# Self attention in a perceiver layer: row sums from the exponential's accumulator instead of products with ones

### What does this kernel compute?

```python
q = _unit_norm(q); k = _unit_norm(k)          # then a rotation of every other head
logits = jnp.einsum('bshd,bthd->bhst', q, k) * q_gain[None, :, None, None]
logits = jnp.where(causal[None, None], logits, jnp.finfo(logits.dtype).min)
attn = jax.nn.softmax(logits, axis=-1)
y = jnp.einsum('bhst,bthd->bshd', attn, v).reshape(B, S, Dm)
return y @ w_out
```

### What does the change do?

The exponentials also write their row sums, per token and head, through the accumulator. DVE inverts these eight columns per group, POOL spreads each inverse over the 32 channels of its head (a tile of 128 tokens by two halves by 128 channels), and PE transposes the two blocks of 128 x 128 into the half bank in which the products of ones had put the sums. DVE then copies the values' half bank into `xnT` and multiplies it there by the transposed inverses. The 24 products of ones per group and the reciprocal over 256 columns are gone.

```diff
+            for g in range(HG):                                  # POOL
+                pool.wait_ge(s_inr, g + 1)
+                if g:
+                    pool.wait_ge(s_pv, g)
+                pool.tensor_tensor(s_wide.rearrange("p h (r d) -> p (h r) d", d=HD),
+                                   ones_f[:, :].unsqueeze(1).to_broadcast([P, TH * 4, HD]),
+                                   s_inv[:, g % 2].unsqueeze(2).to_broadcast([P, TH * 4, HD]), ALU.mult).then_inc(s_wd, 1)
...
                 dve.tensor_copy(s_probsT[:, 2], bank[PT_BANKS[2]].rearrange("p (r t) -> p r t", r=4)).then_inc(s_spd, 1)
+                dve.wait_ge(s_e, 8 * g + 8)
+                dve.reciprocal(s_inv[:, g % 2], s_sum[:, g % 2]).then_inc(s_inr, 1)
                 if g + 1 < HG:
                     row_max(2 * g + 3)
 
                 dve.wait_ge(s_pv, g + 1)
-                ch.step(dve.reciprocal(y_inv, bank[1][:, TOK:2 * TOK]))
-                dve.tensor_tensor(xnT[:, g, :], bank[1][:, 0:TOK], y_inv, ALU.mult).then_inc(s_yn, 1)
+                ch.step(dve.tensor_copy(xnT[:, g, :], bank[1][:, 0:TOK]))
+                dve.tensor_tensor(xnT[:, g, :], xnT[:, g, :], bank[1][:, TOK:2 * TOK], ALU.mult).then_inc(s_yn, 1)
...
                         act.activation(s_probs[:, b, r, cols], bank[2 + r][:, cols], ACT.Exp,
                                        bias=s_nmax[:, b, 4 * half + r:4 * half + r + 1],
-                                       scale=head_r[:, half, 4 * g + r:4 * g + r + 1]).then_inc(s_e, 1)
+                                       scale=head_r[:, half, 4 * g + r:4 * g + r + 1],
+                                       accum_out=s_sum[:, b, 4 * half + r:4 * half + r + 1]).then_inc(s_e, 1)
...
-                for at, left in ((0, lambda k, head: v_sb[:, k, head]), (TOK, lambda k, head: ones_f[:, :])):
-                    for dst, j, k in ((0, 2, 0), (P, 0, 0), (P, 1, 1)):
-                        for r in range(4):
-                            head = slice((4 * g + r) * HD, (4 * g + r + 1) * HD)
-                            last = pe.matmul(bank[1][r * HD:(r + 1) * HD, at + dst:at + dst + P], left(k, head),
-                                             s_probsT[:, j, r, :], start=(k == 0), stop=(j != 0))
+                for dst, j, k in ((0, 2, 0), (P, 0, 0), (P, 1, 1)):
+                    for r in range(4):
+                        head = slice((4 * g + r) * HD, (4 * g + r + 1) * HD)
+                        pe.matmul(bank[1][r * HD:(r + 1) * HD, dst:dst + P], v_sb[:, k, head],
+                                  s_probsT[:, j, r, :], start=(k == 0), stop=(j != 0))
+                pe.wait_ge(s_wd, g + 1)
+                for half in range(TH):
+                    last = pe.transpose(bank[1][:, TOK + half * P:TOK + (half + 1) * P], s_wide[:, half], ident[:, :])
                 last.then_inc(s_pv, 1)
```

More of the change, by code:

```diff
@@ L150, in perceiver @@
         s_probsT = carve([P, 3, 4, P])
-        y_inv = carve([P, TOK])
+        s_wide = carve([P, TH, P])
         carve = carver(RING * TEAM_W, END)
@@ L202, in perceiver @@
         s_max = sb("s_max", [P, 2, TH * 4])
+        s_sum = sb("s_sum", [P, 2, TH * 4])
+        s_inv = sb("s_inv", [P, 2, TH * 4])
         s_nmax = sb("s_nmax", [P, 2, TH * 4])
@@ L255, in perceiver @@
         s_rotk = sem("keys_rotated")
+        s_inr = sem("self_sums_inverted")
+        s_wd = sem("self_sums_spread")
         s_qkp = sem("qkT_in_psum")
```

### Where does the old version spend its time?

The page is one execution under the profiler, slowest core; times in us unless marked ns, Lnnn a source line. Parts: engine busy times, 40 slices in busy tenths (PEclk is TensorE's granted clock), DMA queues, the critical chain, the costliest instruction groups (busy, mean ns, idle before and its releaser), DMA issues.

```text
span 368.6 us, 9572 instructions
## 1 busy us (share of the span) xinstructions
PE 317.6 (86%) x3302; PEld 179.4 (49%) x3303; DVE 160.9 (44%) x447; ACT 119.4 (32%) x192; POOL 49.4 (13%) x99
## 2 busy tenths in 40 slices
PE   0499999889978488999999989999989999898474
PEld 0453544446753365545554644555544554454232
DVE  7742464963773752333333332433343333432203
ACT  1111201136650323443334333533344333443201
POOL 4000002200000323111211121111211121111100
PEclk9999999995898859999999999999999999999869
DMA  2799999600000005929797859989889898998901
GB/s 62 297 399 347 326 337 322 209 2 2 2 2 0 0 2 169 330 78 344 259 333 260 283 196 314 311 293 346 294 294 345 294 322 300 299 359 295 336 12 57
DMA packets 40767, 83.22 MB, mean 226 GB/s; under 512 B 5672, under 2 KB 14000, under 8 KB 40624
## 3 DMA queue, kind: packets, MB, share of 16 engines
q1 hardware_dynamic: 40336, 82.99, 67.4%
q10 hardware_dynamic: 416, 0.04, 0.1%
HBM read 82.49 MB, written 0.52 MB: 225 GB/s over the span
## 4 chain that ended last, share of the span: by engine, by line
PE 53%; SPq 22%; DVE 11%; issue 8%; ACT 3%; DMA 1%; POOLq 0%; POOL 0%; DVEq 0%; ACTq 0%
SPq L358 18%; PE psum L1127 11%; PE psum L1096 7%; PE psum L1152 7%; PE psum L1065 4%; PE psum L911 4%; PE psum L950 4%; PE psum L923 4%; SPq L348 3%; PE psum L1011 2%; PE psum L1035 2%; PE psum L902 1%; PE psum L1042 1%; DMA store<-n_L_ffn_down_proj_w_dram 1%; ACT store L826 1%
## 5 line engine op out<-in xcount | busy, mean ns | idle before, releaser
L1127 PE MATMUL psum<-store 128*32 128x384 f32 x896 | 80.4, 500 | 18.3 <-issue 10.5
L1127 PEld LDWEIGHTS psum<-store 128*32 128x32 f32 x896 | 27.7, 111 | 63.5 <-issue 63.5
L1096 PEld LDWEIGHTS psum<-store 128*128 128x128 bf16 x696 | 40.6, 99 | 19.5 <-issue 12.3
L1096 PE MATMUL psum<-store 128*128 128x128 bf16 x696 | 45.7, 222 | 1.2 <-DVE store L719 0.9
L1152 PE MATMUL psum<-store 128*32 128x256 f32 (+1 forms) x896 | 46.6, 387 | 0.0
L878 ACT ACTIVATE y_parts<-psum,w_slot 128x512 fp32r<-128x512 f32 x28 | 19.2, 687 | 68.4 <-PE psum L1152 68.4
L515 POOL TENSOR_TENSOR store<-store 128x256 f32<-128x256 bf16 x28 | 17.2, 616 | 157.5 <-PE psum L1136 156.9
L873 ACT ACT_TABLE_LOAD x28 | 35.9, 1283 | 7.4 <-issue 7.2
L1065 PE MATMUL psum<-y_parts,place_T 128*128 128x512 f32 x120 | 36.2, 424 | 1.7 <-DVE y_parts L756 1.7
L754 DVE TENSOR_SCALAR place_T<-psum 128x256 fp32r<-128x256 f32 x28 | 11.9, 425 | 51.5 <-PE psum L1152 51.5
L1152 PEld LDWEIGHTS psum<-store 128*32 128x32 f32 (+1 forms) x896 | 16.8, 107 | 26.5 <-issue 11.5
(11 more groups left out here) (209 smaller groups left out, 337.6 us busy)
## 6 DMA issues: line engine op xcount, KB each, us to landing
store<-n_L_ffn_gate_proj_w_dram SPq DMA_DIRECT2D x64, 384.0 KB, 4.4
store<-in_L_ffn_up_proj_w_dram SPq DMA_DIRECT2D x64, 384.0 KB, 4.8
store<-n_L_ffn_down_proj_w_dram SPq DMA_DIRECT2D x64, 256.0 KB, 4.8
store<-n_L_ffn_down_proj_w_dram SPq DMA_DIRECT2D x128, 64.0 KB, 4.7
store<-in_L_attn_w_qkv_dram SPq DMA_DIRECT2D x1, 3072.0 KB, 14.6
store<-in_ctx_dram SPq DMA_DIRECT2D x2, 1024.0 KB, 6.4
store<-in_L_attn_w_out_dram SPq DMA_DIRECT2D x1, 1024.0 KB, 16.9
x_sb<-in_x_dram SPq DMA_DIRECT2D x1, 512.0 KB, 4.3
```

The lines of the kernel that those rows point to most:

```text
L1096: last = pe.matmul(bank[3][:, c * P:(c + 1) * P], xparts[:, h, part, c, :], chosen_slots[:, h], start=(k == 0), stop=(k == 3 * TH - 1))
L1127: last = pe.matmul(bank[0][quarter, 0:2 * INTER], xs[:, c, quarter], w[:, :, c, :], start=(c == 0), stop=(c == DC - 1))
```

### How fast was the old version?

| what | value |
|---|---|
| median of 3 runs (lowest to highest) | 372.12 us (371.73 to 374.31) |
| the profiled execution, its own time | 371.09 us |
| its span in the trace | 368.6 us |
| PE busy | 317.6 us, 86% of the span |
| DVE busy | 160.9 us, 44% |
| ACT busy | 119.4 us, 32% |
| POOL busy | 49.4 us, 13% |
| chain that ended last, by engine | PE 53%, SPq 22%, DVE 11%, issue 8%, ACT 3% |
| products of L1035 (values and ones), busy time on PE | 4.1 us and 4.1 us, x96 each |
| DVE reciprocal of L677 | x4, 1758 ns each |
| granted clock of TensorE, 97.9 to 108.0 us | 1.00 |
| granted clock of TensorE, 111.95 to 117.2 us | 0.70 |

### What was expected?

TensorE's in-order queue was taken to mostly set the pace in the first three groups, the exposed chain in the last. From 372.12 us, 1.3 us off for the division and 0.1 for the products gave 370.7 us, range 369.0 to 372.6.

### Faster or slower?

The changed kernel took 372.91 us, median of 34 executions (369.33 to 376.13); the kernel before, measured beside it, 371.15 us (34 executions, 366.09 to 374.56). So it got slower by 1.8 us, 0.5%, where 370.7 us had been forecast.

What follows compares the result with a forecast made beforehand.

Steps and rivals of the forecast that it cites:

- The clock: Before the projection: TensorE idles less, which at a granted clock of 0.70 could add up to half a microsecond; not counted.
- The reads: On ACT, behind each exponential: an accumulator read delays the next exponential by 0.09 us, about 0.7 us for eight.
- In the middle groups: The reads' 0.7 us use up TensorE's gain from missing products, so the last exponentials end about where they did.
- The wide reciprocal goes and a copy comes: Last group's tail on DVE: 1.77 us removed, a 0.43 us copy added, division ready 1.3 us earlier.
- The second string: Behind the last copy: small reciprocal, POOL's spread, two transposes, handovers, some 1.4 us; about 0.65 us exposed past value products.
- The sum: At the projection: 1.3 us from the division, 0.1 from the products, nothing net from ACT, thus 1.4 us earlier.
- The rival that was named: Last three groups: reads cost 0.19 us each, ACT sets the pace, about 373.2 us; no chance of its own given.
- The start of the sum: Whole kernel before the change: 372.12 us, the time from which the forecast was reckoned.

Runs made afterwards that it cites:

- the last experiments: Changed kernel with five unread products of 256 columns in the last group's waits, 369.27 us; changed kernel once more, unaltered, 373.75 us; kernel before beside them, 370.75 us.

### Why was the prediction wrong?

The main cause: the change takes work from TensorE in a stage where it waits in turn for other engines, and it is then granted a lower clock; in the last group of the self attention the clock falls to half before the last value products and the projection. With five useless products put into those waits, the changed kernel took 369.27 us instead of 373.75 beside it; the time from the last group's exponentials to the first addition behind the projection fell from 13.96 to 11.83 us, and the average granted clock rose from 0.936 to 0.952. With the 96 removed products put back instead, and everything else of the change kept, the kernel took 371.31 us, 1.6 us less than the changed kernel and as much as the kernel before beside it (371.18), at an average clock of 0.949. So the other parts of the change, the accumulator's reads and the shorter division, about cancel in the whole time, and the removed products make the loss. (The intervals of the two ratios to the kernel before, 0.9975 to 1.0070 with the products and 1.0061 to 1.0120 without, just overlap; the clocks are what sets the two apart.) Below a mean clock of 0.94 lay 32 of the changed kernel's 48 listed executions, 12 of 48 of the kernel before, and none of the 22 with products put in.

The Trainium skill, "TensorE: Matmul & The Clock Gate", Part 1, says that a hardware block sets TensorE's clock, half or full, by how busy it has been of late. These traces agree: busy 1.09 and 1.12 of the two microseconds from 105 to 107 in the changed kernel, and the clock fell at 108.2 and 107.5; busy 1.84 of them with the five products, and it didn't fall. But idle time isn't always followed by a fall: in the kernel before with nothing but the accumulators added TensorE did nothing from 111 to 113 us, and the clock stayed full until 125.7.

Point by point:

- *The clock: TensorE idles less before the projection, which could gain up to half a microsecond; not counted.* This is the step that failed: a term put at nothing, and named only as a gain, was a loss. It looked at the idle time behind the value products alone, which did shrink (from 2.34 us to 0.97). The new idle time lies ahead of them: with the products of ones gone TensorE waited between 105 and 108.7 us for exponentials and then for ACT's copies, the value products took 1.51 us instead of 0.86, and the first eight instructions of the projection 5.32 us, where a full clock gave 3.71.
- *The reads cost 0.09 us each, 0.7 us for eight.* Right: eight exponentials went from 3.36 to 4.07 us. The Trainium skill, "ScalarE: Activation LUTs", section "What ACT_TABLE_LOAD costs", has ACTIVATE instructions that follow each other back to back overlap by about 93 ns. The trace agrees and shows the same overlap for the read between two of them: an exponential ends at 82.85 us, its read of 0.19 us starts at 82.76, and the next exponential starts at 82.85.
- *In the middle groups the reads use up what TensorE wins, so the last exponentials end about where they did.* Half wrong: the last group's exponentials started 0.15 us earlier (102.98 against 103.13), but they carry their own 0.7 us and ended 0.56 us later. That should have stood in the sum, as 0.6 us lost.
- *The wide reciprocal goes and a copy comes, 1.3 us won.* Right: 1.77 us were replaced by 0.43.
- *The second string stays exposed by 0.65 us.* Mis-sized: of this string (small reciprocal, POOL's spread, two transposes on PE) the first two were hidden. POOL had finished at 109.24 us, the value products at 110.17; at full clock, with the five products in the waits, POOL at 109.28 and the value products at 109.76. Only the two transposes stood exposed, 0.63 us at half clock and 0.38 at full.
- *The sum, 1.4 us won at the projection: 1.3 from the division, 0.1 from the products.* The projection started 0.19 us earlier. The last group's own reads took 0.56 us of the 1.4, and from the start of the last value products to the division took 2.17 us instead of 1.59, 0.6 us more where 0.1 less had been forecast, since the clock was at half. The projection itself, for which no cost had been set, gained nothing: 5.32 us against 5.27. At full clock in both, the stretch named above took 11.83 us with the change (and the five products in its waits) and 12.57 in the program of before, so the change is worth 0.7 us there, or by an estimate 0.9 without the 0.2 us by which the five products held up the value products.
- *The rival that was named, ACT setting the pace with reads of 0.19 us, 373.2 us.* Its time was near by luck: a read cost 0.09 us, and ACT's reads were not what made the loss. By its own terms (0.8 us lost in each of three groups, 1.4 won) it comes to 373.1.
- *The start of the sum, 372.12 us.* It was the median of three executions; the 34 executions beside the changed kernel gave 371.15. From its own start the forecast was 1.4 us faster; measured was 1.8 us slower than the kernel beside it.

The traced executions hide the cause more than they show it. Their 3.4 us arose mostly at the first team of experts, where the clock came back at 145.8 us instead of 139.0 after TensorE had been equally busy. In the tail they are even, 14.12 and 14.11 us, since the kernel before lost its clock there too, only later (111.7 us). Another execution of the changed kernel had it back at 138.2 us (its span was 370.9 us); the kernel before with nothing but accumulators added came back as late as 146. Where the clock falls and returns there differs between executions, and 4.5 us separated two executions of one program at the projection. That the cause is the removed work rests on the averages over many executions, not on this pair of traces.

What stays open: the tail explains 2.1 of the 4.5 us that the five products brought. The rest lies elsewhere, where single traces can't be compared. A full clock in the tail was followed by an earlier next fall in these traces: in the two of the changed kernel with products put in it fell next at 121.9 and 123.4 us, in the changed kernel at 124.6 and 125.3. The kernel before also lost its clock in the tail in its trace, at 111.7 us, and didn't in another execution of the same program; how often it falls just there was not measured. Nor was the kernel before timed with the five products in its own waits, so they may repair more than the change had spoiled. Why the kernel before with the accumulators alone was 2.2 us slower, with 0.7 us of it seen, is open too.

### What carries over to other kernels?

Where TensorE waits in turn for other engines, work taken from it can cost more than it saved: look at the granted clock from the moment of the wait on, and price what follows at half speed as a rival of its own. Before a kernel is judged by two traces, set the times of many executions against their mean clocks; here the kernels are 0.4 us apart in one order at equal clock, and 1.8 us in the other order by the medians. The comparison at equal clock leaves out what a change does to the clock itself, so it explains the loss and doesn't excuse it. If such work is to be removed all the same, a few unread products in the waits can pay for it, as the five did here (369.27 us against 373.75).

### What did the runs show of the hardware?

- Executions of one program differ by up to 8.5 us (366.4 to 374.9 for the kernel before beside the last experiments), and their mean granted clocks go from 0.935 to 0.965 with them.
- The clock stayed full through 2.3 us in which TensorE did nothing (the kernel before with accumulators added, 110.9 to 113.2 us), and with the same waits in the same program it fell in one execution (111.7 us) and not in another.
- The clock fell in the tail though TensorE had not stood still for long: from 105.1 us on it did three bursts of transposes of 0.55 us each, 0.44 us apart, had been idle since 107.6 us, and the clock fell at 108.2 us.
- 24 products of 32 columns by 128 and two transposes took 1.51 and 0.63 us at the half clock, 0.86 and 0.38 us at the full one, a factor of 1.7 to 1.8; the first eight instructions of the projection went from 3.71 to 5.32 us, since the clock came back at 115.0 us in their midst.
- A reciprocal of 256 columns took 1.77 us on DVE and one of 8 columns 0.19 us, a copy of 256 columns 0.43 us.
